# Two transformer layers on one NeuronCore: projections, feed-forward products and gate pairs issued in two pieces around a position's edge

## The chip, the core and the metric

The kernel runs on one core of a Trainium2 chip. The core has five engines with instruction streams of their own: TensorE (PE in the profile; PEld are its weight loads), VectorE (DVE), ScalarE (ACT), GpSimd (POOL) and SyncE (SP, which here only issues DMAs). Each works through its instructions in the order in which they are written and waits on semaphores for the others. The metric is the device time of one execution in microseconds, and less is better.

## The reference

A residual stream `x` of 2048 rows by 128 goes through two attention layers and two feed-forward layers, each behind a layer norm. Both attentions are causal with 16 heads of 8 and a rotation of q and k by position. Cut to what matters:

```python
x = x + attn0(layernorm(x))    # qkv by one matrix, rotation by log_scale and frequencies, causal softmax, w_o
x = x + ffn0(layernorm(x))     # binarised 128->512->128 weights, exact gelu, biases
x = x + attn1(layernorm(x))    # W_q, W_k, W_v, W_o, rotary angles, causal softmax
x = x + ffn1(layernorm(x))     # dequantised: down(silu(x @ w_gate.T) * (x @ w_up.T))
```

## The kernel before

The 2048 rows are four blocks `b` of 512. The work of an attention is cut into units `(l, b, g)`: layer, block of queries and group of four heads, 32 in all (`UNITS`). Every unit is treated in steps of 128 rows. A softmax needs two passes over its scores: a pass that computes them with queries on the partitions and takes row maxima (`maxima` on PE, line 659, with a causal term by line 663; `reduce` on DVE, lines 940 and 947), and, at least six positions after the unit's last maxima, a pass that computes them again with keys on the partitions (`scores`, line 681), exponentiates them on ACT (`exps`, line 1112), masks the diagonal ones on POOL (`mask`, line 1303) and multiplies them by the values two positions later (`product`, line 710).

The whole program is a list of positions (`POSITIONS`, -1 to 355). `plan()` gives each position p at most one step of maxima (`M_AT`), one of exponentials (`E_AT`), one product (`PV_AT`), and a list of side jobs (`SIDE[p]`): layer-norm work, transposes (`xt`, `at`, `out`, `maxt`), projections `q`, `k`, `v`, `proj`, feed-forward products `up` and `down`, and more. Each engine walks the same list. On PE a position has two turns: in turn 0 it issues scores of the first pair of heads, maxima of the first pair, then the early side jobs (`EARLY`, all that PE does), then the first half of the product's columns; in turn 1 the scores and maxima of the second pair and the second half. Where a position has a job of `WHOLE_JOBS`, the product is issued whole in turn 1 (`WHOLE`). Steps whose tiles are 256 columns or narrower do both pairs in turn 0 (`max_merged`, `exp_merged`).

A projection `q` or `k` is two fp32 products of 512 columns into two banks (line 742). A gate pair is `up` of layer 1: the gate product (line 787), then the up product (line 789). A `down` makes two tiles of 128 columns, each a chain of four (layer 0) or three (layer 1) products (line 802).

What these jobs write, and what the maxima write, goes through one ring of two places of two PSUM banks (`m_bank`; `M_USE` numbers the uses in program order). A use waits until the use before the last one has been read by DVE:

```python
def m_bank(use):
    if use >= 2:
        pe.wait_ge(m_read, use - 1)
    return 2 * (use % 2)
```

Scores and the other jobs have a ring of three banks that ACT frees (`e_bank`). Behind a projection `q`: DVE multiplies it by cosines and sines (`turn_pairs`, line 977), which frees the place; POOL splits it into three bf16 terms in five instructions (`split`, lines 545 to 551), and SP copies those to the rows that maxima and scores read. After the last maxima of a unit DVE takes the negative maximum (line 954), POOL splits it in two (`split_max`, job `msplit`, lines 1290 and 1291), PE transposes it two positions later (`turn_max`, job `maxt`, line 721). POOL takes its jobs in the order of `SIDE[p]`. Position 83 holds `q(1,1)`, its split, then `msplit 10`; position 85 holds `k(1,1)`, its split, then `maxt 10`. Positions 203 and 205 are the same for `q(1,3)`, `k(1,3)` and unit 20. Positions 0 and 1 hold `q(0,1)` and `k(0,1)` and no scores; `k(0,1)` is split by DVE and ACT together (lines 920 to 924 and 1141), and its twelve DMAs are issued by ACT (line 562).

Of the kernel before, what the change touches and what calls it, by code (L numbers as in the profile page):

```python
# [13 lines left out]
P = 128  # L14
# [222 lines left out]

def side_jobs(p, early):
    return [job for job in SIDE[p] if (job[0] in EARLY and p >= 0) == early]
# [3 lines left out]
WHOLE = {p for p in POSITIONS if any(job[0] in WHOLE_JOBS for job in SIDE[p])}  # L243
# [100 lines left out]
def build(nc, x_in, w_qkv, w_o0, log_scale, w1, b1, w2, b2, w_q, w_k, w_v, w_o1, w_gate, w_up, w_down, out):  # L344
    ctx = ExitStack()
    with ctx:
# [281 lines left out]
        def tensor(pe):  # L628
# [103 lines left out]
            def project_qk(job):  # L732

                kind, l, b = job
                bank = m_bank(M_USE[job])
                pe.wait_ge(e_read, E_USE["xt", l, b, 0] + 1)
                if l == 0:
                    pe.wait_ge(wqk_ready, 1)
                else:
                    pe.wait_ge(e_read, E_USE["turn", 0] + 1)  # L740
# [39 lines left out]
            def up(job):  # L780
                l, b, c = job[1:]
                pe.wait_ge(e_read, E_USE["xt", l, b, 1] + 1)
                for n in ((1,), (3, 4))[l]:
                    pe.wait_ge(e_read, E_USE["turn", n] + 1)
                if l == 1:
                    bank = m_bank(M_USE[job])
                    pe.matmul(PS[:, bank, :], WGT[:, P * c:P * (c + 1)], XNT[:, :], start=True, stop=True)\  # L787
                      .then_inc(gate_full, 1)
                    pe.matmul(PS[:, bank + 1, :], WUT[:, P * c:P * (c + 1)], XNT[:, :], start=True, stop=True)\
                      .then_inc(m_full, 1)  # L790
# [4 lines left out]
            def down(job):  # L795
                l, b, half = job[1:]
                bank = m_bank(M_USE[job])
                pe.wait_ge(*hidden_done(job))
                pe.wait_ge(e_read, E_USE["turn", (2, 5)[l]] + 1)
                for t in range(2 * half, 2 * half + 2):  # L800
# [3 lines left out]
                last.then_inc(m_full, 1)  # L804
# [21 lines left out]
            def side_job(job):  # L826
# [4 lines left out]
                if job[0] in ("q", "k"):  # L831
                    project_qk(job)
# [8 lines left out]
                if job[0] == "up":  # L841
                    up(job)
                if job[0] == "down":
                    down(job)
# [6 lines left out]
            for p in POSITIONS:  # L851
# [569 lines left out]
```

## Time and profile before

| | |
|---|---|
| median of 3 runs | 1033.15 us (1024.9 to 1037.51) |
| the profiled execution | 1031.72 us, span 1030.0 us |
| granted TensorE clock, mean over the span | 0.937 |
| PE busy | 919.7 us, 89% |
| DVE busy | 782.2 us, 76% |
| ACT busy | 682.1 us, 66% |
| POOL busy | 330.0 us, 32% |

Busy time of PE is the time in which some matmul is in flight; matmuls overlap, so one's duration is longer than what it adds. What an instruction adds is read from the start of one group to the start of the next. In a row of the timeline an idle time stands in brackets, with what ended it.

### The profile page before, as it was taken

To read this page: it belongs to the slowest core of one execution; us is meant where nothing else is said; L and a number is where in the kernel's file an instruction comes from. 1 tells how busy PE (TensorE), PEld (TensorE's weight loads), DVE (VectorE), ACT (ScalarE), POOL (GpSimd) and SP (SyncE) were. 2 spreads that over 40 slices of the span, in tenths; PEclk is the share of its full clock that TensorE was granted. 3 is DMA by queue.
4 is the path that set the end of the run, shared out by engine and by line. 5 is a ranking of instruction groups with operands and counts; after the bars stand their busy time and mean duration, and the time that the engine had idled before them with its cause. 6 is when DMAs were issued, how large, how long until landed. Compare 5 with 4: busy or idle time off the path is not lost.

```text
span 1030.0 us, 20433 instructions
## 1 busy us (share of the span) xinstructions
PE 919.7 (89%) x8093; PEld 328.6 (32%) x8093; DVE 782.2 (76%) x965; ACT 682.1 (66%) x1341; POOL 330.0 (32%) x558
## 2 busy tenths in 40 slices
PE   3379899998989998999999898989999999999985
PEld 1123332433233322332233323323333232333342
DVE  7865866689767898769987777897888879875123
ACT  2135667664756875758878675676887768888751
POOL 7655876351624112442010262510101110010320
PEclk9668989998989998989999999999999999999897
DMA  4221110010002000000000100200000000000000
GB/s 115 63 61 28 36 50 14 1 51 14 2 1 63 2 2 1 1 10 24 2 2 2 33 1 2 63 1 11 3 2 2 1 11 2 2 3 2 2 11 11
DMA packets 22024, 18.17 MB, mean 18 GB/s; under 512 B 2665, under 2 KB 21801, under 8 KB 21929
## 3 DMA queue, kind: packets, MB, share of 16 engines
q1 hardware_dynamic: 19384, 15.21, 5.3%
q10 hardware_dynamic: 2544, 1.65, 0.6%
q8 instruction: 65, 1.06, 0.4%
q14 instruction: 31, 0.25, 0.1%
HBM read 2.76 MB, written 1.05 MB: 4 GB/s over the span
## 4 chain that ended last, share of the span: by engine, by line
PE 60%; DVE 18%; POOL 11%; issue 5%; ACT 4%; ACTq 1%; DMA 0%; POOLq 0%; DVEq 0%
PE ps L710 21%; PE ps L681 13%; DVE max_parts L947 12%; PE ps L659 9%; PE ps L663 4%; PE ps L802 3%; ACT probs L1112 3%; PE ps L742 2%; POOL x_norm L489 2%; PE ps L787 1%; PE ps L792 1%; POOL probs L1303 1%; PE ps L777 1%; POOL ln_tmp L475 1%; PE ps L729 1%
## 5 line engine op out<-in xcount | busy, mean ns | idle before, releaser
L1112 ACT ACTIVATE probs<-ps 128x512 f32<-128x512 f32 (+2 forms) x1152 | 588.8, 574 | 197.1 <-PE ps L681 187.0
L947 DVE TENSOR_REDUCE max_parts<-ps 128x2 f32<-128x1024 f32 (+1 forms) x512 | 586.2, 1185 | 91.8 <-PE ps L659 58.8
L710 PE MATMUL ps<-probs,v_cols 128*32 128x256 f32 (+2 forms) x4136 | 342.2, 410 | 1.6 <-POOL probs L1303 1.5
L659 PE MATMUL ps<-k_rows,q_rows 48*128 48x512 bf16 (+3 forms) x832 | 162.6, 365 | 16.1 <-DVE max_parts L947 10.7
L681 PE MATMUL ps<-q_rows,k_rows 50*128 50x512 bf16 (+3 forms) x832 | 161.6, 359 | 7.7 <-ACT probs L1112 4.8
L1303 POOL TENSOR_SCALAR_AFFINE_SELECT probs<-probs 128x512 f32<-128x512 f32 x128 | 81.3, 637 | 234.3 <-ACT probs L1112 234.1
L710 PEld LDWEIGHTS ps<-probs,v_cols 128*32 128x32 f32 x4136 | 88.0, 109 | 149.6 <-issue 88.7
L681 PEld LDWEIGHTS ps<-q_rows,k_rows 50*128 50x128 bf16 x832 | 43.5, 94 | 184.6 <-ACT probs L1112 137.0
L681 PE MATMUL ps<-q_rows,k_rows_early 50*128 50x512 bf16 (+1 forms) x448 | 96.9, 370 | 4.0 <-ACT probs L1112 2.3
L940 DVE TENSOR_REDUCE max_parts<-ps 128x4 f32<-128x1024 f32 (+1 forms) x64 | 61.2, 957 | 45.5 <-PE ps L663 45.3
L659 PE MATMUL ps<-k_rows_early,q_rows 48*128 48x512 bf16 (+3 forms) x448 | 92.2, 361 | 1.9 <-DVE max_parts L947 1.3
L1290 POOL CAST neg_max_bf<-neg_max 128x16 bf16<-128x16 f32 x32 | 6.7, 211 | 265.1 <-DVE neg_max L954 265.1
L663 PE MATMUL ps<-causal_b,ident_b 128*128 128x128 bf16 x512 | 75.3, 231 | 0.0
L681 PEld LDWEIGHTS ps<-q_rows,k_rows_early 50*128 50x128 bf16 x448 | 26.5, 93 | 96.7 <-ACT probs L1112 66.0
L729 PE MATMUL ps<-ident_f,x_norm 128*128 128x128 f32 x64 | 13.1, 341 | 49.3 <-DVE x_norm L489 35.9
L659 PEld LDWEIGHTS ps<-k_rows,q_rows 48*128 48x128 bf16 x832 | 42.2, 96 | 43.9 <-DVE max_parts L947 24.5
L663 PEld LDWEIGHTS ps<-causal_b,ident_b 128*128 128x128 bf16 x512 | 29.4, 98 | 65.1 <-issue 56.2
L742 PE MATMUL ps<-x_norm_t,w_qk_perm 128*128 128x512 f32 x64 | 38.8, 740 | 2.2 <-DVE max_parts L947 1.4
L474 POOL TENSOR_SCALAR ln_tmp<-ln_mv 128x4 f32<-128x4 f32 x13 | 3.0, 234 | 94.5 <-DVE ln_mv L962 94.2
L1193 ACT ACTIVATE x_norm_t<-ps 128x512 f32<-128x512 f32 x16 | 9.6, 598 | 35.8 <-PE ps L729 35.8
L758 PE MATMUL ps<-ident_f,o_t 128*128 128x128 f32 x128 | 21.2, 290 | 12.0 <-DVE max_parts L947 7.9
L1191 ACT ACTIVATE neg_max_rows<-ps 8x512 bf16<-8x512 bf16 x32 | 18.4, 573 | 15.4 <-PE ps L721 15.4
(191 smaller groups left out, 744.8 us busy)
## 6 DMA issues: line engine op xcount, KB each, us to landing
q_rows<-qs_terms SPq DMA_DIRECT2D x96, 64.0 KB
k_rows<-ks_terms SPq DMA_DIRECT2D x48, 64.0 KB
k_rows<-ks_terms ACTq DMA_DIRECT2D x24, 64.0 KB
k_rows_early<-ks_terms SPq DMA_DIRECT2D x24, 64.0 KB
x_res<-in_L_attn_x SPq DMA_DIRECT2D x4, 256.0 KB, 6.7
q_rows<-neg_max_rows SPq DMA_DIRECT2D x64, 4.0 KB
out_x<-x_res SPq DMA_DIRECT2D x4, 256.0 KB, 2.3
w_t<-in_L_ffn_w SPq DMA_DIRECT2D x2, 256.0 KB, 3.9
```

The costliest lines, as they stand in the source:

```text
L659: last = pe.matmul(PS[:, bank + e, at:at + w], Q[rows, b, 2 * g + pair, P * q:P * (q + 1)], k[rows, 2 * g + pair, 0:w], start=True, stop=( ...
L663: last = pe.matmul(PS[:, bank + e, at + w - P:at + w], IDB[:, :], CM[:, :], start=False, stop=True)
L681: last = pe.matmul(PS[:, bank, at:at + BLK - q0], k[rows, 2 * g + pair, P * (kt % TPB):P * (kt % TPB + 1)], Q[rows, b, 2 * g + pair, q0:BL ...
L710: last = pe.matmul(PS[32 * j:32 * (j + 1), O_BANK, q0 + lo:q0 + hi], VX[:, l, kt, v:v + 32], PR[:, s, at + lo:at + hi], start=(kt == 0 and ...
L729: last = pe.transpose(PS[:, bank, P * t:P * (t + 1)], XN[:, t, :], IDF[:, :])
L742: last = pe.matmul(PS[:, bank + n, :], WQK[:, l, (0, 2)[kind == "k"] + n, :], XNT[:, :], start=True, stop=True)
L758: last = pe.transpose(PS[:, bank, P * q:P * (q + 1)], OT[:, P * q:P * (q + 1)], IDF[:, :])
L802: last = pe.matmul(PS[:, bank, P * (t % 2):P * (t % 2 + 1)], HT[:, c, P * t:P * (t + 1)], (W2T, WDT)[l][:, c, :], start=(c == 0), stop=(c ...
L940: dve.tensor_reduce(MX[:, c, q, :].rearrange("p (r e) -> p e r", e=2), PS[:, 2 * (use % 2):2 * (use % 2) + 2, 0:2 * w] .rearrange("p e (r ...
L947: dve.tensor_reduce(MX[:, c, q, 2 * pair:2 * pair + 2], PS[:, 2 * (use % 2):2 * (use % 2) + 2, 0:w], AX.X, ALU.max).then_inc(m_read, 1)
L1112: act.activation(PR[:, slot + i, 0:w_all], PS[:, E_BANK0 + use % E_BANKS, 0:w_all], ACT.Exp, scale=SCALE)\
L1303: pool.affine_select(out=v, in_=v, compare_op=ALU.is_ge, fill=0.0, base=0, pattern=pattern, channel_multiplier=-1).then_inc(masked, 1)
```

## The change

A job is "in two" if it is a `q`, `k`, `down` or a gate pair and its position and the next both have maxima. There are 32 of them; another 12 (the two projections of position -1, and gate pairs and downs of the last two blocks, from position 334) stay as they were. Piece 0 is the first product (q, k), the gate product, or the first tile (down); it holds the waits. Piece 1 is the rest, with the signal that the job is full. PE now issues piece 0 in turn 1, behind the second maxima and ahead of the product's second half, and piece 1 at the next position, behind the first scores and ahead of the first maxima. As these jobs no longer count for `WHOLE`, 30 of the 32 positions issue their product in two halves again (135 and 227 have another job that keeps it whole). On DVE and ACT the job moves behind the position's second maxima and exponentials, since `side_jobs(p, True)` no longer has it; its place in the ring moves accordingly.

```diff
+def in_two(p, job):
+    return p in M_AT and p + 1 in M_AT and (job[0] in ("q", "k", "down") or job[0] == "up" and job[1] == 1)
+
 def side_jobs(p, early):
-    return [job for job in SIDE[p] if (job[0] in EARLY and p >= 0) == early]
-WHOLE = {p for p in POSITIONS if any(job[0] in WHOLE_JOBS for job in SIDE[p])}
+    return [job for job in SIDE[p] if (job[0] in EARLY and p >= 0 and not in_two(p, job)) == early]
+
+def pieces(p):
+    return [job for job in SIDE[p] if in_two(p, job)]
+
+WHOLE = {p for p in POSITIONS if any(job[0] in WHOLE_JOBS and not in_two(p, job) for job in SIDE[p])}
...
-            def project_qk(job):
+            def project_qk(job, parts):
...
-                for n in range(2):
+                for n in parts:
                     last = pe.matmul(PS[:, bank + n, :], WQK[:, l, (0, 2)[kind == "k"] + n, :], XNT[:, :],
                                      start=True, stop=True)
-                last.then_inc(m_full, 1)
+                if 1 in parts:
+                    last.then_inc(m_full, 1)
...
                     if e_now and (turn == 0 or not exp_merged(*e_now)):
                         for pair in ((0, 1) if exp_merged(*e_now) else (turn,)):
                             scores(*e_now, pair)
+                    if turn == 0 and p >= 0:
+                        for job in pieces(p - 1):
+                            side_job(job, (1,))
                     if m_now and (turn == 0 or not max_merged(*m_now)):
                         maxima(*m_now, (0, 1) if max_merged(*m_now) else (turn,))
                     if turn == 0:
                         for job in side_jobs(p, True):
                             side_job(job)
+                    else:
+                        for job in pieces(p):
+                            side_job(job, (0,))
                     if pv_now:
                         product(*pv_now, turn, p in WHOLE)
                 for job in side_jobs(p, False):
-                    side_job(job)
+                    if not in_two(p, job):
+                        side_job(job)
```

`up` and `down` get the same `parts` (gate and up product, first and second tile). Two places of PE and one of DVE show what this does to the order. PE at the edge of positions 83 and 84 before, where `q(1,1)` stands: L681 scores, L659 and L663 maxima, L742 the projection, L710 products.

```order
L681 MATMUL ps<-q_rows,k_rows 128x512 x2
L659 MATMUL ps<-k_rows,q_rows 128x512 x2
L663 MATMUL ps<-causal_b,ident_b 128x128 x2
L742 MATMUL ps<-x_norm_t,w_qk_perm 128x512 x2
L681 MATMUL ps<-q_rows,k_rows 128x512 x2
L659 MATMUL ps<-k_rows,q_rows 128x512 x2
L663 MATMUL ps<-causal_b,ident_b 128x128 x2
L710 MATMUL ps<-probs,v_cols 32x512 x4
```

PE at the same place now (L690 scores, L668 and L672 maxima, L753 the projection, L719 products):

```order
L668 MATMUL ps<-k_rows,q_rows 128x512 x2
L672 MATMUL ps<-causal_b,ident_b 128x128 x2
L719 MATMUL ps<-probs,v_cols 32x256 x4
L690 MATMUL ps<-q_rows,k_rows 128x512 x2
L668 MATMUL ps<-k_rows,q_rows 128x512 x2
L672 MATMUL ps<-causal_b,ident_b 128x128 x2
L753 MATMUL ps<-x_norm_t,w_qk_perm 128x512
L719 MATMUL ps<-probs,v_cols 32x256 x4
L690 MATMUL ps<-q_rows,k_rows 128x512 x2
L753 MATMUL ps<-x_norm_t,w_qk_perm 128x512
L668 MATMUL ps<-k_rows,q_rows 128x512 x2
L719 MATMUL ps<-probs,v_cols 32x256 x4
```

The projection left its place between the first maxima and the second scores; its first half stands behind the second maxima, its second half in position 84 behind the first scores, and the product is in two halves.

PE at position 85 before, two positions later, where `k(1,1)` stands ahead of the transpose of the maxima (L721):

```order
L681 MATMUL ps<-q_rows,k_rows 128x512 x2
L659 MATMUL ps<-k_rows,q_rows 128x512 x2
L742 MATMUL ps<-x_norm_t,w_qk_perm 128x512 x2
L721 MATMUL ps<-ident_b,neg_max_bf 8x128 x4
L681 MATMUL ps<-q_rows,k_rows 128x512 x2
L659 MATMUL ps<-k_rows,q_rows 128x512 x2
L710 MATMUL ps<-probs,v_cols 32x512 x4
```

PE at position 85 now (L730 is the transpose):

```order
L690 MATMUL ps<-q_rows,k_rows 128x512 x2
L668 MATMUL ps<-k_rows,q_rows 128x512 x2
L730 MATMUL ps<-ident_b,neg_max_bf 8x128 x4
L719 MATMUL ps<-probs,v_cols 32x256 x4
L690 MATMUL ps<-q_rows,k_rows 128x512 x2
L668 MATMUL ps<-k_rows,q_rows 128x512 x2
L753 MATMUL ps<-x_norm_t,w_qk_perm 128x512
L719 MATMUL ps<-probs,v_cols 32x256 x4
L690 MATMUL ps<-q_rows,k_rows 128x384 x2
L753 MATMUL ps<-x_norm_t,w_qk_perm 128x512
```

The transpose, which stood behind the whole of `k`, stands right behind the first maxima, ahead of all of `k`.

DVE at the start of the positions, 0 to 3, before: L947 and L940 are row maxima, L977 the multiplication of a projection, L920 the first step of the split of `k(0,1)`.

```order
L947 TENSOR_REDUCE max_parts<-ps 128x2
L977 TENSOR_TENSOR qs_turned<-ps,cos_sin 128x1024
L947 TENSOR_REDUCE max_parts<-ps 128x2 x2
L977 TENSOR_TENSOR ks_turned<-ps,cos_sin 128x1024
L947 TENSOR_REDUCE max_parts<-ps 128x2
L920 TENSOR_TENSOR ks_turned<-ks_turned 128x512
```

DVE at the same place now (L973, L1003 and L946 in their stead):

```order
L973 TENSOR_REDUCE max_parts<-ps 128x2 x2
L1003 TENSOR_TENSOR qs_turned<-ps,cos_sin 128x1024
L973 TENSOR_REDUCE max_parts<-ps 128x2 x2
L1003 TENSOR_TENSOR ks_turned<-ps,cos_sin 128x1024
L946 TENSOR_TENSOR ks_turned<-ks_turned 128x512
```

Each multiplication moved behind one more reduction, and the split of `k(0,1)` follows its multiplication directly.

## Rows read from the trace of the kernel before

**Rows 1.** The page's part 1: busy time, share, instructions of each engine

```profile
PE 919.7 (89%) x8093; PEld 328.6 (32%) x8093; DVE 782.2 (76%) x965; ACT 682.1 (66%) x1341; POOL 330.0 (32%) x558
```

**Rows 2.** Waits of PE: line, what for, us in total, times, longest

```profile
PE ps L659 <- DVE max_parts L947: 12.0, 24, 2.4
PE ps L721 <- POOL neg_max_bf L1291: 4.5, 2, 3.1
```

**Rows 3.** Timeline of PE, plain position 94: start, us, instruction

```profile
340.45 0.38 PE L659 MATMUL ps<-k_rows,q_rows 48*128 48x512 bf16 x2
340.76 0.64 PE L710 MATMUL ps<-probs,v_cols 128*32 128x256 f32 x8
341.34 0.41 PE L681 MATMUL ps<-q_rows,k_rows 50*128 50x512 bf16 x2
...
342.47 0.39 PE L681 MATMUL ps<-q_rows,k_rows 50*128 50x512 bf16 x2
```

**Rows 4.** Timeline of PE, position 83, to the start of position 84

```profile
309.26 0.38 PE L659 MATMUL ps<-k_rows,q_rows 48*128 48x512 bf16 x2
...
309.69 1.94 PE L742 MATMUL ps<-x_norm_t,w_qk_perm 128*128 128x512 f32 x4
311.56 0.39 PE L681 MATMUL ps<-q_rows,k_rows 50*128 50x512 bf16 x2
...
312.31 1.07 PE L710 MATMUL ps<-probs,v_cols 128*32 128x512 f32 x8
313.31 0.39 PE L681 MATMUL ps<-q_rows,k_rows 50*128 50x512 bf16 x2
```

**Rows 5.** Timeline of DVE, position 83

```profile
309.89 1.22 DVE L947 TENSOR_REDUCE max_parts<-ps 128x2 f32<-128x1024 f32 x1 [0.53 <-PE ps L663]
311.66 1.23 DVE L977 TENSOR_TENSOR qs_turned<-ps,cos_sin 128x1024 f32<-128x1024 f32 x1 [0.55 <-PE ps L742]
```

**Rows 6.** Timeline of POOL, positions 83 to 85

```profile
313.04 1.26 POOL L545 TENSOR_TENSOR qs_turned<-qs_turned 128x512 f32<-128x512 f32 x1 [7.20 <-DVE qs_turned L977]
...
318.35 0.22 POOL L1291 TENSOR_TENSOR neg_max_bf<-neg_max,neg_max_bf 128x16 bf16<-128x16 f32 x1
```

**Rows 7.** Timeline of PE, position 85

```profile
316.71 1.98 PE L742 MATMUL ps<-x_norm_t,w_qk_perm 128*128 128x512 f32 x4 [0.54 <-DVE max_parts L947]
318.71 0.38 PE L721 MATMUL ps<-ident_b,neg_max_bf 128*8 128x128 bf16 x4
```

**Rows 8.** Timeline of POOL, positions 203 to 205

```profile
643.74 1.27 POOL L545 TENSOR_TENSOR qs_turned<-qs_turned 128x512 f32<-128x512 f32 x1 [1.74 <-DVE qs_turned L977]
...
649.06 0.22 POOL L1291 TENSOR_TENSOR neg_max_bf<-neg_max,neg_max_bf 128x16 bf16<-128x16 f32 x1
```

**Rows 9.** Timeline of PE, position 205

```profile
649.42 0.38 PE L721 MATMUL ps<-ident_b,neg_max_bf 128*8 128x128 bf16 x4 [1.44 <-POOL neg_max_bf L1291]
```

**Rows 10.** Timeline of PE, position 189, a transpose behind a long wait

```profile
592.23 0.89 PE L729 MATMUL ps<-ident_f,x_norm 128*128 128x128 f32 x4 [2.48 <-POOL x_norm L489]
```

**Rows 11.** Window behind it: us, busy PE, PEld, DVE, ACT, POOL, granted clock, DMA

```profile
592.00:596.00 4.00, 3.69 (x20) 1.01 (x20) 1.23 (x1) 1.73 (x4) 2.54 (x4) 0.57 0.00 0
```

**Rows 12.** Timeline of DVE, position 0: the multiplication of q(0,1)

```profile
46.52 1.22 DVE L977 TENSOR_TENSOR qs_turned<-ps,cos_sin 128x1024 f32<-128x1024 f32 x1
```

**Rows 13.** Chain that ended last, stretch 44 to 90: start, us, what

```profile
48.92 3.79 PE ps L742 x4
...
54.83 0.61 DVE ks_turned L920
...
73.83 0.58 PE ps L721 x4
```

**Rows 14.** Timeline of PE, position 32, behind ACT's sines and two table loads

```profile
145.04 0.39 PE L681 MATMUL ps<-q_rows,k_rows 50*128 50x512 bf16 x1 [1.77 <-ACT probs L1112]
```

**Rows 15.** Timeline of PE, position 79, the transpose of a unit's output

```profile
296.94 0.63 PE L758 MATMUL ps<-ident_f,o_t 128*128 128x128 f32 x4 [0.46 <-ACT o_t L1124]
...
298.51 0.39 PE L659 MATMUL ps<-k_rows,q_rows 48*128 48x512 bf16 x2 [0.62 <-ACT probs L1112]
```

More of the change, by code:

```diff
@@ L778, in project_attention, with up @@
                 last.then_inc(m_full, 1)
-            def up(job):
+            def up(job, parts):
                 l, b, c = job[1:]
-                pe.wait_ge(e_read, E_USE["xt", l, b, 1] + 1)
-                for n in ((1,), (3, 4))[l]:
-                    pe.wait_ge(e_read, E_USE["turn", n] + 1)
+                if 0 in parts:
+                    pe.wait_ge(e_read, E_USE["xt", l, b, 1] + 1)
+                    for n in ((1,), (3, 4))[l]:
+                        pe.wait_ge(e_read, E_USE["turn", n] + 1)
                 if l == 1:
[L786 to L790, printed above, removed]
+                    bank = 2 * (M_USE[job] % 2)
+                    if 0 in parts:
+                        m_bank(M_USE[job])
+                        pe.matmul(PS[:, bank, :], WGT[:, P * c:P * (c + 1)], XNT[:, :], start=True, stop=True)\
+                          .then_inc(gate_full, 1)
+                    if 1 in parts:
+                        pe.matmul(PS[:, bank + 1, :], WUT[:, P * c:P * (c + 1)], XNT[:, :], start=True, stop=True)\
+                          .then_inc(m_full, 1)
                 else:
@@ L793, in up, with down @@
                       .then_inc(e_full, 1)
-            def down(job):
+            def down(job, parts):
                 l, b, half = job[1:]
[L797 to L800, printed above, removed]
+                bank = 2 * (M_USE[job] % 2)
+                if 0 in parts:
+                    m_bank(M_USE[job])
+                    pe.wait_ge(*hidden_done(job))
+                    pe.wait_ge(e_read, E_USE["turn", (2, 5)[l]] + 1)
+                for t in (2 * half + part for part in parts):
                     for c in range(CHUNKS[l]):
@@ L803, in down @@
                                          (W2T, WDT)[l][:, c, :], start=(c == 0), stop=(c == CHUNKS[l] - 1))
-                last.then_inc(m_full, 1)
+                if 1 in parts:
+                    last.then_inc(m_full, 1)
             def spread(job):
@@ L824, in turn_weights, with side_job @@
                 last.then_inc(e_full, 1)
-            def side_job(job):
+            def side_job(job, parts=(0, 1)):
                 if job[0] == "maxt":
@@ L831, in side_job @@
                 if job[0] in ("q", "k"):
-                    project_qk(job)
+                    project_qk(job, parts)
                 if job[0] == "v":
@@ L841, in side_job @@
                 if job[0] == "up":
-                    up(job)
+                    up(job, parts)
                 if job[0] == "down":
-                    down(job)
+                    down(job, parts)
                 if job[0] == "turn":
```

14 lines of the change are left out of this document (8 added, 6 removed).

## The prediction

> **What bounds the kernel now.** I read the page's busy shares first [rows 1]. PE is in flight 89% of the span, but matmuls overlap, so the share alone proves nothing. The timeline of PE in a plain position settles it [rows 3]: from one set of scores to the next there are 1.13 us (341.34 to 342.47), made of maxima 0.31 (340.45 to 340.76), half a product 0.58 (340.76 to 341.34) and scores, the rest, 0.24, with no idle time between them. A reduction takes 1.22 us by itself and nearly the same pitch, so DVE is close behind PE there. In a position with a side job PE is clearly the one. In position 83 [rows 4] the projection adds 1.87 us (309.69 to 311.56), PE again has no idle time, and DVE waits twice, 0.53 us for the first maxima and 0.55 us for the projection [rows 5]. So what this change can save is only time in which PE waits. That is little: 12.0 us for DVE in 24 waits, 2.4 of them in one wait at the start, and 4.5 us for POOL's split of the maxima [rows 2].
>
> **The change part by part.** The number of matmuls of each job stays. Ahead of each part stands what I add to the profiled execution's own time, 1031.7 us, which is 1.5 us under the median of the runs shown.
>
> *Products in two halves, +5.5.* The whole product of position 83 costs 1.00 us (312.31 to 313.31) [rows 4]; two halves cost 2 x 0.58, and one more change from maxima to product 0.31 instead of about 0.22 [rows 3]: 1.16 + 0.09 - 1.00 = 0.24 us. Of the 30 positions that go back to halves three have no product and four have one of 128 columns, which is one piece anyway. 23 x 0.24 = 5.5. Nothing hides it, since PE has no idle time there.
>
> *The piece waits for the first reduction, +5.* A side job used to take the ring place of the position before. Now it is the third use of its own position and takes the place of the first maxima, so PE waits until DVE has reduced them. In position 83 the new order would be: first maxima 309.26, product half 309.69, scores 310.27, maxima 310.5, piece 0 ready at 310.9. DVE's first reduction ends at 309.89 + 1.22 = 311.1 [rows 4, 5]. That is 0.2 us of wait. Where the half product in front is missing (merged steps, 128 columns) it is 0.2 + 0.58 = 0.8 at most, and where one piece follows another it is around 0.5, since the multiplication of the first delays the reduction. Behind PE's wait stand the product's second half and the next scores, and ACT waits for those. With 27 jobs outside the start and the cases below, 27 x 0.2 = 5.4 is the even estimate; some fall where the clock is low and PE is late anyway, so I take 5. Bounds: 0 and 27 x 0.55 = 15.
>
> *Two transposes of maxima now wait for POOL, +7.5.* In position 83 the end of `q` moves behind piece 0 (311.1 to 312.05), a product half, the next scores and piece 1: to 313.8 instead of 311.56, 2.2 us later. DVE's multiplication, POOL's five instructions and, behind them in POOL's queue, the split of unit 10's maxima shift with it: POOL started at 313.04 and ended at 318.57 [rows 6], now 320.8. PE needs that at the transpose of position 85. Before, all of `k` stood in front of it and covered the chain to the last tenth (PE started the transpose at 318.71 without a wait [rows 7]). Now `k` stands behind it, and PE comes there at 313.8 + maxima 0.31, product 0.58, scores and maxima 0.53, product 0.58, scores and maxima 0.53 = 316.3, and waits 4.5 us. Against the old order the transpose is 2.2 us later and 2.0 us of `k` are still to do: 4.2, less 0.4 that the two parts above have counted, 3.8. Positions 203 and 205 have the same pattern: POOL from 643.74 to 649.28 [rows 8], where PE waited 1.44 us already [rows 9]. It becomes 651.5, the transpose 2.1 later, `k` undone: 4.1 - 0.4 = 3.7. In other places the transpose and the projections are not so close, or POOL is done early.
>
> *The clock behind those two waits, +3.4.* Behind a wait of 2.48 us [rows 10] the next 4 us ran at a granted clock of 0.57 of 2.4 GHz, most of it at the lower level, 1.2 GHz [rows 11]: 4 x 0.43 = 1.7 us each. Bounds: 0, and double.
>
> *The start, +1.6.* Positions 0 and 1 have no scores. `k(0,1)` is on the chain that ended last: product 48.92 to 52.71, first step of its split 54.83, then ACT's DMAs and, at 73.83, a transpose of maxima [rows 13]. DVE's first reduction ends as the multiplication of `q(0,1)` starts, 46.52 [rows 12]. Before, `q` had been issued ahead of it; now its place is free only then. At the speed of rows 13 (3.79 for two products that take 1.87 in rows 4) it ends at 50.4. Multiplication and first reduction of position 1 last till 52.6, only then `k` may start, and ends at 54.5 (upper level) or 56.4 (lower). With 1.2 for its multiplication the split starts at 55.8 to 57.6 instead of 54.83: +1.0 to +2.8.
>
> *Position 32, +1.4.* PE waits there for ACT until 145.04 [rows 14], with all of `k(0,3)` issued before. Now only half a product is in front: 1.97 later work less 0.58.
>
> *What it gives back, -3.7.* In positions 79 and 199 the transpose of a unit's output waits 0.46 us for ACT's copy and the next maxima 0.62 [rows 15]; now the second piece of `down` lies in front of it: -2.2. Of the short waits for DVE [rows 2] I take 1.5 as gone, those where a job came right behind a late second reduction.
>
> Sum: 5.5 + 5 + 7.5 + 3.4 + 1.6 + 1.4 - 3.7 = 20.7, so 1031.7 + 20.7 = 1052 us. DMAs are the same ones; those of q and k rows leave about 2 us later, and no position needs them soon, apart from those of `k(0,1)` above.
>
> **The rivals.** *POOL is not late.* If the transposes find their splits ready, their wait and the clock's loss fall away, and 1052 - 10.9 = 1041 remains. For it: only two places carry 10.9 us. Against it: POOL's queue is in order and its start follows the multiplication within 0.2 us in both.
>
> *It gets faster.* The mechanism: PE is not the engine that paces, and the position's DVE waits are what costs. Then DVE goes straight from the first reduction to the second, the job's product is ready when DVE is, and one of the two waits of rows 5 goes: 32 x 0.54 = 17 us, 1014 us. It decides from the point at which the half step of PE can shrink under 1.13 us. The page "Trainium Kernel Development and Optimization" of the Trainium skill speaks for it (section Performance Expectations): matmul busy time says little on how near TensorE is to its limit, the share of weight loads says more, and that share is 32% here [rows 1]. By that rule PE has room and this rival is the result; by the rows' pitch it has none. Against the rival: PE's starts in position 83 follow each other at the same steps as in a plain one.
>
> *The ring binds everywhere.* With waits of 0.5 us at each piece (15 instead of 5), the clock's loss doubled and the start at its upper bound: 1052 + 10 + 3.4 + 1.2 = 1067 us.
>
> **How the numbers follow.** The forecast, 1043 to 1062 us: 0.60. POOL not late, 1034 to 1043: 0.22. Faster, 1000 to 1030: 0.06, half of it beyond 2%. The ring everywhere, 1062 to 1075: 0.12. The range that leaves out 2 in 10 is 1036 to 1064. About 2% is what a measurement of this kernel can tell from no change; against the median of 1033.15 that is 1053.8 above and 1012.5 below. The forecast lies close under the upper limit, so I split it: 0.28 of its 0.60 beyond. Slower by over 2%: 0.28 + 0.12 = 0.40. Faster by over 2%: 0.03. Within: 0.57.
>
> **What would show it.** Right: in the new profile the transpose of maxima waits for POOL's split 4 to 5 us at two places, and a window of low clock follows each; product halves in nearly all positions; the first piece of `q` waits some tenths for a reduction; the output transposes of two positions no longer wait; the split of `k(0,1)` starts after 55.8. Wrong: the sum of PE's waits for DVE falls, the half steps of PE fall under 1.13 us, or the transposes start without a wait.

## The result: slower by 2.8%, and the profile after

| | before | after |
|---|---|---|
| median of 4 runs each, us | 1035.33 | 1061.66 |
| ratio to before, 95% interval | | 1.0279 [1.0229, 1.0329] |
| profiled execution: time, span, us | 1031.72, 1030.0 | 1060.67, 1058.9 |
| mean granted TensorE clock, share of 2.4 GHz | 0.937 | 0.924 |

The profiled executions differ by 28.9 us; the prediction had 20.7. All ratios compare executions in the fast state, and one execution of the kernel before in the series of g1_halves, of 2203.66 us, is outside them. The page's part 1 of the changed kernel answers [rows 1]:

```profile
PE 938.0 (89%) x8269; PEld 333.1 (31%) x8269; DVE 781.0 (74%) x965; ACT 682.8 (64%) x1341; POOL 330.0 (31%) x558
```

PE is in flight 18.3 us longer for the same arithmetic (176 more instructions, all of them from 22 products that now come in halves, 8 more each), part of it at the lower clock; the other engines differ by at most 1.2 us. The waits of PE (line, what for, us in total, times, longest) answer [rows 2]:

```profile
PE ps L730 <- POOL neg_max_bf L1317: 12.3, 3, 5.0
...
PE ps L770 <- DVE max_parts L973: 9.0, 17, 0.7
PE ps L668 <- DVE max_parts L973: 8.6, 25, 0.7
PE ps L690 <- ACT probs L1138: 8.4, 6, 3.1
PE ps L753 <- DVE max_parts L973: 5.2, 5, 3.9
```

Two more rows of the kernel before, beside them:

```profile
PE ps L758 <- DVE max_parts L947: 7.9, 15, 0.7
...
PE ps L742 <- DVE max_parts L947: 1.4, 4, 0.5
```

The wait for POOL grew from 4.5 to 12.3 us. The waits of maxima for DVE fell from 12.0 to 8.6, but those of the projections grew from 1.4 to 5.2, of which 3.9 are one wait at the start, and those of the output transposes from 7.9 to 9.0. Over all lines, PE's waits for a reduction sum to 26.8 us before and 29.5 after. Timeline of PE in position 83, beside [rows 4]:

```profile
318.31 0.39 PE L690 MATMUL ps<-q_rows,k_rows 50*128 50x512 bf16 x2
318.54 0.38 PE L668 MATMUL ps<-k_rows,q_rows 48*128 48x512 bf16 x2
318.85 0.29 PE L672 MATMUL ps<-causal_b,ident_b 128*128 128x128 bf16 x2
319.07 0.64 PE L719 MATMUL ps<-probs,v_cols 128*32 128x256 f32 x8
319.64 0.39 PE L690 MATMUL ps<-q_rows,k_rows 50*128 50x512 bf16 x2
319.87 0.38 PE L668 MATMUL ps<-k_rows,q_rows 48*128 48x512 bf16 x2
320.18 0.29 PE L672 MATMUL ps<-causal_b,ident_b 128*128 128x128 bf16 x2
320.45 1.13 PE L753 MATMUL ps<-x_norm_t,w_qk_perm 128*128 128x512 f32 x2
321.51 0.64 PE L719 MATMUL ps<-probs,v_cols 128*32 128x256 f32 x8
322.08 0.39 PE L690 MATMUL ps<-q_rows,k_rows 50*128 50x512 bf16 x2
322.40 1.12 PE L753 MATMUL ps<-x_norm_t,w_qk_perm 128*128 128x512 f32 x2
323.46 0.39 PE L668 MATMUL ps<-k_rows,q_rows 48*128 48x512 bf16 x2
```

Each piece occupies PE for 1.06 us (320.45 to 321.51, 322.40 to 323.46): 2.12 for the two, where both together took 1.87. The step from scores to the second piece is 0.32 us (322.08 to 322.40), from scores to maxima 0.24 in [rows 3].

The POOL chain, beside [rows 6] and [rows 8]: first and last instruction of each.

```profile
324.94 1.27 POOL L554 TENSOR_TENSOR qs_turned<-qs_turned 128x512 f32<-128x512 f32 x1 [8.87 <-DVE qs_turned L1003]
...
330.25 0.22 POOL L1317 TENSOR_TENSOR neg_max_bf<-neg_max,neg_max_bf 128x16 bf16<-128x16 f32 x1
...
666.06 1.26 POOL L554 TENSOR_TENSOR qs_turned<-qs_turned 128x512 f32<-128x512 f32 x1 [4.25 <-DVE qs_turned L1003]
...
671.36 0.22 POOL L1317 TENSOR_TENSOR neg_max_bf<-neg_max,neg_max_bf 128x16 bf16<-128x16 f32 x1
```

What PE does then, beside [rows 7] and [rows 9], and a window of 4 us about each transpose (columns as in [rows 11]; the first opens 1.1 us ahead of its transpose, the second 0.3):

```profile
330.61 0.47 PE L730 MATMUL ps<-ident_b,neg_max_bf 128*8 128x128 bf16 x3 [4.25 <-POOL neg_max_bf L1317]
...
671.73 0.48 PE L730 MATMUL ps<-ident_b,neg_max_bf 128*8 128x128 bf16 x3 [4.99 <-POOL neg_max_bf L1317]
```

```profile
329.50:333.50 4.00, 2.89 (x17) 1.22 (x18) 0.44 (x1) 1.47 (x3) 0.89 (x3) 0.50 0.35 98
671.40:675.40 4.00, 3.67 (x18) 1.22 (x18) 1.23 (x1) 1.67 (x3) 0.78 (x2) 0.50 0.36 100
```

In both windows the granted clock is 0.50, the lower level (1.2 GHz), behind a PE that stood for over 4 us. With the start of every position on PE in both traces, worked out from the order of its instructions, the difference can be laid out (us, after less before):

| positions | forecast | measured |
|---|---|---|
| up to 12 (start) | +1.6 | +2.4 |
| 32 | +1.4 | +0.3 |
| 85 and 205 | 7.5 + 3.4 = +10.9 | +9.5 |
| 47 others, of a job or right behind one | 5.5 + 5 - 3.7 = +6.8 | +17.6 |
| all others, 288 | 0 | +0.2 |

Its sum is 30.0; it ends where the last position starts, and the span goes on behind it. Of the fourth line, 1.16, 1.06 and 1.45 us lie in positions 86, 206 and 33, where the second pieces of `k` from 85, 205 and 32 now stand. Counted with the stalls, the first two make 11.7 us for the 10.9 forecast; position 32 with the third comes to 1.8 for 1.4. Then 13.9 us in 44 positions remain beside the forecast of 6.8. That is where the sum falls short.

### The profile page after: what moved, and what is told of

Read it like the earlier page. It is cut to its first block, busy times and chain, and to the rows that moved or that the text cites. A ratio compares the mean times of both kernels' runs of the same rounds, so it can differ in the third digit from the quotient of the medians.

```text
span 1058.9 us, 20785 instructions
## 1 busy us (share of the span) xinstructions
PE 938.0 (89%) x8269; PEld 333.1 (31%) x8269; DVE 781.0 (74%) x965; ACT 682.8 (64%) x1341; POOL 330.0 (31%) x558
## 4 chain that ended last, share of the span: by engine, by line
PE 62%; DVE 19%; POOL 10%; issue 5%; ACT 3%; ACTq 1%; DMA 0%; POOLq 0%; DVEq 0%
PE ps L719 22%; PE ps L690 14%; DVE max_parts L973 12%; PE ps L668 9%; PE ps L672 4%; PE ps L753 3%; PE ps L820 3%; ACT probs L1138 2%; POOL x_norm L498 1%; PE ps L802 1%; PE ps L805 1%; PE ps L808 1%; PE ps L789 1%; PE ps L738 1%; DVE ks_turned L1003 1%
## 5 line engine op out<-in xcount | busy, mean ns | idle before, releaser
L973 DVE TENSOR_REDUCE max_parts<-ps 128x2 f32<-128x1024 f32 (+1 forms) x512 | 585.4, 1185 | 97.6 <-PE ps L668 65.4
L719 PE MATMUL ps<-probs,v_cols 128*32 128x256 f32 (+2 forms) x4312 | 348.2, 401 | 1.8 <-POOL probs L1329 1.6
L668 PE MATMUL ps<-k_rows,q_rows 48*128 48x512 bf16 (+3 forms) x832 | 164.9, 368 | 12.4 <-DVE max_parts L973 7.4
L690 PE MATMUL ps<-q_rows,k_rows 50*128 50x512 bf16 (+3 forms) x832 | 164.1, 365 | 8.6 <-ACT probs L1138 6.1
L719 PEld LDWEIGHTS ps<-probs,v_cols 128*32 128x32 f32 x4312 | 92.5, 110 | 161.0 <-issue 98.4
L690 PE MATMUL ps<-q_rows,k_rows_early 50*128 50x512 bf16 (+1 forms) x448 | 97.0, 371 | 4.1 <-ACT probs L1138 2.3
L690 PEld LDWEIGHTS ps<-q_rows,k_rows 50*128 50x128 bf16 x832 | 43.7, 94 | 178.5 <-ACT probs L1138 130.0
L668 PE MATMUL ps<-k_rows_early,q_rows 48*128 48x512 bf16 (+3 forms) x448 | 92.6, 365 | 1.4 <-DVE max_parts L973 1.3
L672 PE MATMUL ps<-causal_b,ident_b 128*128 128x128 bf16 x512 | 75.7, 232 | 0.0
L668 PEld LDWEIGHTS ps<-k_rows,q_rows 48*128 48x128 bf16 x832 | 42.3, 96 | 51.2 <-DVE max_parts L973 19.3
L690 PEld LDWEIGHTS ps<-q_rows,k_rows_early 50*128 50x128 bf16 x448 | 26.2, 93 | 95.5 <-ACT probs L1138 67.7
L672 PEld LDWEIGHTS ps<-causal_b,ident_b 128*128 128x128 bf16 x512 | 29.5, 98 | 64.3 <-issue 55.1
L753 PE MATMUL ps<-x_norm_t,w_qk_perm 128*128 128x512 f32 x64 | 43.8, 787 | 6.0 <-DVE max_parts L973 5.2
L770 PE MATMUL ps<-ident_f,o_t 128*128 128x128 f32 x128 | 21.5, 293 | 12.3 <-DVE max_parts L973 9.0
```

Source lines behind the costliest of these rows:

```text
L668: last = pe.matmul(PS[:, bank + e, at:at + w], Q[rows, b, 2 * g + pair, P * q:P * (q + 1)], k[rows, 2 * g + pair, 0:w], start=True, stop=( ...
L672: last = pe.matmul(PS[:, bank + e, at + w - P:at + w], IDB[:, :], CM[:, :], start=False, stop=True)
L690: last = pe.matmul(PS[:, bank, at:at + BLK - q0], k[rows, 2 * g + pair, P * (kt % TPB):P * (kt % TPB + 1)], Q[rows, b, 2 * g + pair, q0:BL ...
L719: last = pe.matmul(PS[32 * j:32 * (j + 1), O_BANK, q0 + lo:q0 + hi], VX[:, l, kt, v:v + 32], PR[:, s, at + lo:at + hi], start=(kt == 0 and ...
L770: last = pe.transpose(PS[:, bank, P * q:P * (q + 1)], OT[:, P * q:P * (q + 1)], IDF[:, :])
L973: dve.tensor_reduce(MX[:, c, q, 2 * pair:2 * pair + 2], PS[:, 2 * (use % 2):2 * (use % 2) + 2, 0:w], AX.X, ALU.max).then_inc(m_read, 1)
```

## The experiments

Ratios are to the kernel before in the same series, whose medians were 1032.2 to 1035.4 us. Differences between two runs are given by their medians; where the runs are of different series they hold only to a microsecond or two. Figures of single positions are of each run's profiled execution.

| run | edit | us | ratio, 95% interval |
|---|---|---|---|
| e1_whole | product whole | 1074.27 | 1.0389 [1.0335, 1.0442] |
| e2_msplit | maxima's split first on POOL | 1055.05 | 1.0206 [1.0154, 1.0258] |
| e3_behind | first piece behind the product | 1062.01 | 1.0268 [1.0206, 1.0329] |
| e4_late | whole job behind second maxima | 1050.10 | 1.0160 [1.0110, 1.0210] |
| f1_late_msplit | e4 and e2 | 1037.08 | 1.0027 [0.9994, 1.0059] |
| f3_apart | e4, pieces apart in the position | 1056.19 | 1.0209 [1.0155, 1.0264] |
| e6_before_msplit | before, split first on POOL | 1027.77 | 0.9932 [0.9905, 0.9960] |
| e7_qk | pieces for q and k only | 1058.69 | 1.0213 [1.0158, 1.0268] |
| g1_halves | before, products in halves | 1033.34 | 1.0005 [0.9978, 1.0031] |
| g2_not_there | no pieces at 83, 85, 203, 205 | 1052.71 | 1.0194 [1.0133, 1.0255] |
| e8_ffn | pieces for down and gate only | 1044.85 | 1.0118 [1.0043, 1.0193] |
| h1_late_some | f1, 5 jobs as before | 1036.86 | 1.0027 [0.9985, 1.0068] |

### POOL's order: e2_msplit, g2_not_there, e6_before_msplit

```diff
 SIDE, M_AT, E_AT, PV_AT, POSITIONS = plan()
+for p in POSITIONS:
+    SIDE[p].sort(key=lambda job: job[0] != "msplit")
```

> The changed kernel, but POOL takes the split of a unit's maxima ahead of the split of a projection of the same position (positions 83 and 203). Theory A: the waits of the two transposes at positions 85 and 205 (4.25 and 4.99 us in the changed kernel's profile) vanish, and with them the low clock behind them: 2 x 3.8 + 3.4 = 11 us faster, about 1051; PE's time in positions 85 and 205 falls from about 10 to under 5 us each. Rival B: the waits are only shifted, since the split of q now comes later and k behind it: under 3 us faster, 1059 or more. Rival C: the waits vanish but the low clock stays: 7.5 us faster, 1054.

The sort does more than the expectation names: it puts every split of maxima first in its position, so on POOL it also passes, among others, the cosines and the norm of position 7 and the cubes of 71 and 191. The run is 7.3 thousandths under the changed kernel, 6.6 us by the medians. Timeline of PE in position 85:

```profile
325.13 0.39 PE L670 MATMUL ps<-k_rows,q_rows 48*128 48x512 bf16 x2
325.45 0.33 PE L732 MATMUL ps<-ident_b,neg_max_bf 128*8 128x128 bf16 x3
```

The transposes no longer wait and positions 85 and 205 are 5.7 and 6.5 us shorter: 12.2 together, of which the run shows half. Its time is near the 1054 of rival C, but not by C's mechanism: from 325.45 on the granted clock is 1.00 for 6 us. The 288 positions whose work did not change are 7.9 us longer in this trace. The same edit on the kernel before:

> The kernel before with the split of the maxima moved ahead of the turned q and k on POOL, and nothing else. In its trace the transpose of position 205 waits 1.44 us and that of position 85 0.57 us at most, so if POOL's order gains only where a transpose is late, this gives 1 to 2 us: 1031.5 to 1033 beside 1033.6. If it gains 6 us or more here too (1028 or less), then its gain on the changed kernel says nothing about the change, and the theory that the pieces made POOL late falls.

It gained 0.7% there as well. By the condition on record the theory of the late POOL would fall, but the condition was set wrongly: I had counted the waits of 1.44 and 0.57 us and passed over the 3.1 us that [rows 2] give as the longest. That is the transpose of position 9 of the kernel before, whose split stands behind the cosines and the norm of position 7:

```profile
73.83 0.58 PE L721 MATMUL ps<-ident_b,neg_max_bf 128*8 128x128 bf16 x4 [3.10 <-POOL neg_max_bf L1291]
```

Position 9 became 3.1 us shorter and position 10 gave 1.8 back; 205 gained 1.5. The rest of the 7.7 us lies in positions in which no such wait was taken away, the largest parts by the trace in those that had run at the lower clock (30, 32, 77, 129); why they run at the upper one now stays open. So e2_msplit alone does not show that the pieces made POOL late. The direct run is this, POOL's order untouched:

```diff
-    return p in M_AT and p + 1 in M_AT and (job[0] in ("q", "k", "down") or ...)
+    return p in M_AT and p + 1 in M_AT and p not in (83, 85, 203, 205) and (...)
```

> The changed kernel without pieces at four positions: the projections of q and k at 83, 85, 203 and 205 stay as in the kernel before, the other 28 jobs are in two pieces; POOL's order is not touched. The run with the split of the maxima ahead gained 6.6 us on the changed kernel but as much on the kernel before (7.7), which left open whether the pieces made POOL late at all. Theory A (they did, there): positions 85 and 205 go back from 9.79 and 10.10 us to 5.0 and 5.4, which is 9.5, and four jobs less are 2.3 (0.58 each by the other positions): the ratio to before falls from 1.028 by 0.011, 1049 to 1052 us beside 1035.4, and the wait for POOL at the transposes is 4.5 us in total, not 12.3. Rival: the lateness stands on the general shift of the two queues and not on those four jobs: only the 2.3 us, 1059 or more.

```profile
329.58 1.98 PE L753 MATMUL ps<-x_norm_t,w_qk_perm 128*128 128x512 f32 x4 [0.55 <-DVE max_parts L973]
331.59 0.38 PE L730 MATMUL ps<-ident_b,neg_max_bf 128*8 128x128 bf16 x4
```

Positions 85 and 205 fell from 9.79 and 10.10 to 5.01 and 5.39 us, the very figures of before, 86 and 206 by the 1.16 and 1.06 of the second pieces, and the wait for POOL to "4.5, 2". In the trace that is theory A to the tenth. The median, 1052.7, stands just above what A expected, and its interval, up to 1.0255, still takes in the rival's 1059; so it is the trace that decides between them. The unchanged positions are 9.0 us longer in this trace, whose execution took 5.9 us more than the median.

### What the pieces themselves cost: e4_late, f3_apart

```diff
-                    if turn == 0 and p >= 0:
-                        for job in pieces(p - 1):
-                            side_job(job, (1,))
...
                         for job in pieces(p):
-                            side_job(job, (0,))
+                            side_job(job, (0, 1))
```

> The changed kernel, but the whole job stands behind the second maxima and nothing is left for the next position: moved, not split. The two products of a projection back to back take 1.87 us in the kernel before, and two pieces 1.06 each plus 0.1 for one more change of kind in the changed one. Theory D (the split itself costs 0.3 us or more per job): 8 to 10 us faster than 1061.7, 1052 to 1054. Rival E (what costs is the place behind the second maxima: ring wait, product halves, POOL late): within 3 us of the changed kernel, apart from about 1 us that POOL is earlier at two positions.

11.6 us faster than the changed kernel, more than the 8 to 10 of theory D, with all its other parts, the wait for POOL of 11.2 us among them. PE's busy time fell from 938.0 to 926.7. But here the place changes too. f3_apart leaves the whole job's place and parts the two products within the position:

```diff
                         for job in pieces(p):
-                            side_job(job, (0, 1))
+                            side_job(job, (0,))
                     if pv_now:
                         product(*pv_now, turn, p in WHOLE)
+                    if turn == 1:
+                        for job in pieces(p):
+                            side_job(job, (1,))
```

> The kernel with whole jobs behind the second maxima (1050.1 us), with one thing changed back: the second half of each of the 32 jobs is issued behind the product of the same position, so that the two halves are apart again, but within one position, with no position's end, no scores and no first reduction between them. Theory D (parting two products of a job costs in itself, 0.30 us for each of 32 jobs, as positions 51 to 54, 83 to 84, 222 to 224 show between the two traces: +0.86 and -1.16): 1050.1 + 9.6 = 1059.7 us, 1057 to 1062, with busy time of PE up by 8 to 11 us on 926.7. Rival E (what cost was the place in the next position, between the scores and the maxima, by the pair of banks and by the maxima that start later): within 2.5 us of 1050, and PE busy near 927.

+6.1 us by the medians and 5.1 by the ratios, whose intervals overlap: between the two expectations and nearer to D. PE in position 83, e4_late and then f3_apart, from the job to the next scores:

```profile
317.22 1.98 PE L753 MATMUL ps<-x_norm_t,w_qk_perm 128*128 128x512 f32 x4
319.13 0.64 PE L719 MATMUL ps<-probs,v_cols 128*32 128x256 f32 x8
319.71 0.39 PE L690 MATMUL ps<-q_rows,k_rows 50*128 50x512 bf16 x2
```

```profile
317.18 1.12 PE L753 MATMUL ps<-x_norm_t,w_qk_perm 128*128 128x512 f32 x2
318.23 0.64 PE L719 MATMUL ps<-probs,v_cols 128*32 128x256 f32 x8
318.80 1.12 PE L753 MATMUL ps<-x_norm_t,w_qk_perm 128*128 128x512 f32 x2
319.86 0.39 PE L690 MATMUL ps<-q_rows,k_rows 50*128 50x512 bf16 x2
```

2.49 us against 2.68, with the same 12 instructions, no wait and the upper clock: parting costs 0.19, and 0.20 in positions 222 to 224. Times 32 that is 6.2 us. So near the measured step it comes by luck, since the waits for POOL also grew by 1.0 (12.2 instead of 11.2): what the rows show is the price of one job, not the whole step. Across the end of the position the second piece also stands between scores and maxima (0.32 instead of 0.24 us). Between e4_late and the changed kernel that makes 0.31 for the job of positions 51 and 52 and as much for 203 and 204 (0.59 and 0.87 over the kernel before against 0.28 and 0.56). At 0.30 for each of 32 jobs it is 9.6 of the 11.6 us.

### Halves and the wait for the reduction: g1_halves, e1_whole, e3_behind

g1_halves takes from the change the set WHOLE alone (`in_two` is defined as there); the jobs stay as before:

```diff
-WHOLE = {p for p in POSITIONS if any(job[0] in WHOLE_JOBS for job in SIDE[p])}
+WHOLE = {p for p in POSITIONS if any(job[0] in WHOLE_JOBS and not in_two(p, job) for job in SIDE[p])}
```

> The kernel before with one part of the change alone: the product of probabilities and values is issued in two halves in the positions in which the change does so (30 positions leave the set of the whole ones, 23 of them have a product that has halves); every job stays whole and ahead of it as before. This is the first term of the prediction, 23 x 0.24 = 5.5 us: 1034.6 + 5.5 = 1040.1 us, 1038 to 1042; between the traces the same step is read as 0.28 in positions 222 to 224 and 275 (6.4 us, 1041). Rival, after the run with the whole product behind the pieces, which was 12.6 us slower and not 5.5 faster: the halves let the scores come earlier and cost nothing, 1036.5 or less.

No difference that can be told (-2.3 to +3.2 us): the term of 5.5 us is too large. In its trace two halves do take 1.14 us for 1.00, but the step from maxima to product, which I had priced at another 0.09, is not paid twice, since the first half follows the job directly. The products in halves are 22, not the 23 of the prediction: five positions, not four, have one of 128 columns. 22 x 0.14 = 3.1 us, just under the upper end of the interval. e1_whole does the reverse on the changed kernel:

```diff
-WHOLE = {p for p in POSITIONS if any(job[0] in WHOLE_JOBS and not in_two(p, job) for job in SIDE[p])}
+WHOLE = {p for p in POSITIONS if any(job[0] in WHOLE_JOBS for job in SIDE[p])}
```

> The changed kernel, but the positions of the 32 jobs issue their product whole again, behind piece 0. Theory A (the sum of the prediction): product halves cost 0.24 us in 23 positions, so this is 5.5 us faster than the changed kernel's 1061.7, about 1056. Rival B (piece 0 waits for DVE's first reduction, which in the changed kernel is 0.74 us at position 137): without a product half in turn 0 PE comes to piece 0 0.58 us earlier and waits that much longer, so nothing is gained or up to 0.34 us per job is lost, 1062 to 1071.

12.6 us slower, beyond the 1071 that rival B allowed and against theory A. PE in position 203, the first piece:

```profile
669.71 0.29 PE L672 MATMUL ps<-causal_b,ident_b 128*128 128x128 bf16 x2
670.77 1.13 PE L753 MATMUL ps<-x_norm_t,w_qk_perm 128*128 128x512 f32 x2 [0.78 <-DVE max_parts L973]
```

With no half product in front the piece waits 0.78 us for the first reduction (0.21 in the changed kernel), the prediction's 0.8. So that mechanism is real, and the half product covers it. In the 47 positions PE's idle time grew by 6.3 us and their time by 7.3; the other positions are 5.1 longer, at the lower clock. e3_behind gives the piece still more cover:

```diff
-                    else:
-                        for job in pieces(p):
-                            side_job(job, (0,))
                     if pv_now:
                         product(*pv_now, turn, p in WHOLE)
+                    if turn == 1:
+                        for job in pieces(p):
+                            side_job(job, (0,))
```

> The changed kernel, but piece 0 stands behind the product's second half, not ahead of it, so DVE has 0.58 us more for the first reduction. Rival B of the ring (piece 0 waits for the first reduction, some tenths to 0.74 us at each of about 27 places): the waits go, about 8 us faster, 1054. Theory A (the work on PE and two waits for POOL are what costs, the ring wait 0.2 each): 0 to 5 us faster, 1057 to 1062, and the two waits for POOL grow by about 0.6 us each.

The same time as the changed kernel, as theory A had it; the waits for POOL did not grow as it expected (12.3 us again). The 47 positions are 3.2 us shorter, 2.1 of it idle time of PE: no more was to be had. The unchanged ones are 5.9 longer, and nothing of it reached the end.

### By kind of job: e7_qk and e8_ffn

```diff
-... and (job[0] in ("q", "k", "down") or job[0] == "up" and job[1] == 1)
+... and job[0] in ("q", "k") and (job[0] in ("q", "k", "down") or ...)
```

> The change for projections of q and k alone: 14 jobs in two pieces; the 12 down products and the 6 gate pairs stay as in the kernel before. Read position by position between the traces of before and after, the stretches with projections hold about 22 to 25 of the 29 us (start 2.3, positions 14 to 17 0.9, 30 to 33 2.9, 51 to 54 1.5, 82 to 88 8.3, 136 to 138 2.4, 203 to 206 6.9, less or more by stretches of low clock), those with down and gate products 5 to 9. So 1033.6 + 22 = 1055.6 us, 1053 to 1058. Rival: the cost goes with the number of split jobs and what stands out is chance of the clock: 14 of 32 jobs, 13 of 29 us, 1046 or less.

```diff
+... and job[0] in ("up", "down") and (job[0] in ("q", "k", "down") or job[0] == "up" and job[1] == 1)
```

> The change for the feed-forward part alone: 12 down products and 6 gate pairs in two pieces, projections as before. By positions between before and after their stretches hold +1.0 (45 to 47), -0.5 (77 to 80), -1 (129 to 131), +2.1 (197 to 199), +3.3 (222 to 228) and +2.8 (270 to 276): 7.7 us, so 1034.6 + 7.7 = 1042 us, 1039 to 1045; with the run of the projections alone at 1.0213 the two shares add to the whole, 1.028. Rival: 18 of 32 jobs carry 18/32 of 28.9 us, 16 us, 1050 or more; then the projections' share was not what their run showed and the shares don't add.

+2.13% and +1.18%. For the projections that is the 22 us expected and not the rival's 13. For the others it is 12 us where 7.7 were expected and 16 by the rival; the interval holds both, so this run does not decide. The sum of the two, 3.3%, does not contradict 2.8%. The 14 projections carry more since both stalls and the start hang on them.

### A form that gains? f1_late_msplit and h1_late_some

f1 has the edits of e4_late and e2_msplit.

> The changed kernel with both edits that gained on their own: each of the 32 jobs issued whole behind the second maxima (that gave 1050.1 us, 11.6 less than the changed kernel), and the split of the maxima put ahead of the turned q and k on POOL (that gave 1055.1, 6.6 less). In the trace of the first of these the two transposes of maxima still wait 3.7 and 4.3 us for POOL. If the two gains are of different work, as the theory has it (one takes the separation of two products away, the other POOL's order), they add: 1050.1 - 6.6 = 1043.5 us, 1041 to 1046, and no wait for POOL at the transposes above 0.5 us. Rival: behind the second maxima the turned q and k come later on POOL, so that the maxima now delay them and the next scores wait for k instead: less than 3 us gained, 1047 or more. All other differences to the kernel before that are left in this one, halves of the product (about 0.28 us in each of 23 positions, 6.4 us) and the first positions (2 to 3 us), would make up the rest of the 10 us to 1033.6.

1037.1: they add, and 6 us more than that. In its trace positions 85 and 205 are 11.0 us shorter than in e4_late. It is level with the kernel before, and 1% over the kernel before with the same order on POOL. h1 leaves the jobs of positions 0, 1, 14, 30 and 32 as before:

> The form of the change that came nearest to the kernel before (jobs whole behind the second maxima, the split of the maxima ahead on POOL: 1037.1 us, ratio 1.0027), and the jobs of positions 0, 1, 14, 30 and 32 left as in the kernel before. Between the traces of this form and of the kernel before with the same order on POOL (0.9932, 1027.8 us), positions up to 12 hold +1.8 us and position 32 +3.1; with 0.1 to 0.3 for 14 and 30 that is 5.3 us: ratio 1.0027 - 0.0051 = 0.9976, 0.994 to 1.001. If the form gains anything of its own it is at or under 0.993, since then only the other 27 jobs differ from the better kernel; the theory that the place behind the second maxima gains nothing, but costs 0.1 to 0.3 us for each job, says 0.996 to 0.999. Rival: the start and position 32 cost nothing once the clock is looked at, and it stays at 1.0027.

1.0027 again, the rival's figure, though the interval reaches down to 0.9985 and into the expected range. In the trace the start and position 32 are 1.5 and 1.9 us shorter, and the unchanged positions 3.9 longer. No form of the change ran clearly under the kernel before; the one that did, e6_before_msplit at 0.9932, has nothing of it.

## Why the prediction was right in part and wrong in its sum

**PE paces, so nothing is gained.** Right. The half step of PE in position 94 is 1.13 us still (358.31 to 359.44). The prediction gave a falling sum of PE's waits for DVE as a sign against it. At the maxima they fell, from 12.0 to 8.6 us, but over all lines they rose, from 26.8 to 29.5: the waits moved and did not go. The rival "It gets faster" rested on the Trainium skill, page "Trainium Kernel Development and Optimization", section Performance Expectations: the share of weight loads says more on how near TensorE is to its limit than that of matmuls. Here that share was 32% before and 31% after, and yet the steps of PE set the pace and the time rose by 28.9 us; as a sign of room for this change the share did not hold.

**"The number of matmuls of each job stays."** The step that failed. The count stays, the time does not. Parted from its twin, a product of 512 columns takes 1.06 us instead of 0.935, and standing between scores and maxima adds 0.08 to 0.10. With 0.30 for each of the 27 jobs outside the start and the stalls that is 8 us for which the sum held nothing; the rows of f3_apart and e4_late show it. Without these 8 us the forecast lay just under a change of 2%, with them it would have been 1060, beyond it. The price stood in the trace of before, where the layer with one product of this size issues it alone (position 193):

```profile
605.98 1.13 PE L792 MATMUL ps<-x_norm_t,w_t 128*128 128x512 f32 x2
607.04 0.39 PE L721 MATMUL ps<-ident_b,neg_max_bf 128*8 128x128 bf16 x4
```

607.04 - 605.98 = 1.06 us; 2 x 1.06 - 1.87 = 0.25 for each job could have been in the sum. Why a product that stands alone takes longer no run here shows.

**Product halves, +5.5.** Too large: +0.5 us measured alone (-2.3 to +3.2). **The piece waits for the first reduction, +5.** The mechanism is right (0.78 us without the half in front), its size not: with the half there position 83 pays 0.06 (0.27 from the causal product to the piece, where position 222 takes 0.21 without a wait), because my order gave too little to maxima and causal products (0.43 and 0.4 us to what follows them, where the trace has 0.53 and 0.58). PE's idle time in the 47 positions rose by 1.2 us in all, what was given back counted in. **Given back, -3.7.** The transpose of position 79 waits 0.19 and the maxima 0.16, beside 0.46 and 0.62 in [rows 15]:

```profile
307.61 0.66 PE L770 MATMUL ps<-ident_f,o_t 128*128 128x128 f32 x4 [0.19 <-DVE x_res L1058]
...
308.74 0.39 PE L668 MATMUL ps<-k_rows,q_rows 48*128 48x512 bf16 x2 [0.16 <-DVE max_parts L973]
```

1.5 us for the two positions, not 2.2. So the 44 positions sum to about 3.1 (halves, at most) + 8 (parting) + 1.2 (waits) + 2.5 to 4 (27 times: the first piece starts 0.21 to 0.27 us after the causal product, the whole job of before 0.12) = 14.8 to 16.3 where 13.9 were measured. With the 0.5 that g1_halves measured for the halves it is 12.2 to 13.7, so the account closes to about 2 us and no better. The last of these terms was not in the prediction's sum either. Halves and waits together came to 4.3 and not 6.8; that this other term makes up for it is luck. The clock can hold little of it: in the 47 positions PE had the lower clock for 27.8 us and not 23.9, which is 2.0 us of lost time at most.

**Two transposes wait for POOL, +7.5, and the clock behind, +3.4.** Right. POOL starts 6.63 us after the position's scores (318.31 to 324.94), 2.6 later than before (4.01), 2.2 forecast; PE waits 4.25 and 4.99 us, 4.5 forecast for the first and 4 to 5 for both; the clock is 0.50 behind both. With positions 86 and 206 it is 11.7 us for 10.9, and in the trace of g2_not_there exactly that is gone.

**The start, +1.6, and position 32, +1.4.** The chain that ended last, beside [rows 13]:

```profile
52.49 3.26 PE ps L753 x4
...
57.03 0.70 DVE ks_turned L946
...
76.28 0.59 PE ps L730 x4
```

The split of k(0,1) starts at 57.03 instead of 54.83: +2.2, within +1.0 to +2.8. In position 32 the wait grew from 1.77 us [rows 14] to 3.12, as the mechanism says (+1.35 for 1.4):

```profile
149.46 0.39 PE L690 MATMUL ps<-q_rows,k_rows 50*128 50x512 bf16 x1 [3.12 <-ACT probs L1138]
```

The position itself grew only by 0.3, since the second product of `k` has left it for position 33, which grew by 1.45: 1.8 together.

**The clock as a whole** was not in the sum beyond the two stalls. The mean went from 0.937 to 0.924. If all the missing clock were lost time it would be 1058.9 x 0.076 = 80.5 us against 1030.0 x 0.063 = 64.9: up to 15.6 us of the 28.9, and less in truth, as part of it passes while PE waits.

## What to carry to other kernels

Before splitting a group of back-to-back products, price each part from a place in the trace where such a product stands alone, and the step from its new neighbours; on an engine that paces, a few tenths for each of 30 jobs are more than the waits that the split can fill. Follow the later end of a moved job through every in-order queue behind it: a small split of maxima queued behind five POOL instructions cost 4 to 5 us twice. And look first at that queue: putting the short, urgent instructions ahead gained 0.7% with no change on PE (interval 0.4 to 1.0%).

## What the runs showed that I had not expected

The granted clock moved time between positions whose work is the same in all kernels. In the 288 such positions, the time above the shortest seen of each adds up to 17.4 us in the trace of e6_before_msplit, 17.8 in before, 18.0 in after, and 26.0 in e2_msplit and 27.0 in g2_not_there. One such place is position 103, the transpose of an output, in the kernel before and in e2_msplit; the waits of PE there are the same:

```profile
361.60 0.66 PE L758 MATMUL ps<-ident_f,o_t 128*128 128x128 f32 x4 [0.57 <-DVE max_parts L947]
```

```profile
372.08 0.65 PE L772 MATMUL ps<-ident_f,o_t 128*128 128x128 f32 x4 [0.57 <-DVE max_parts L975]
```

Yet the windows of 6 us from the start of the position read 1.00 and 0.73 for the granted clock:

```profile
359.90:365.90 6.00, 5.17 (x41) 1.57 (x44) 5.66 (x8) 4.88 (x10) 0.00 (x0) 1.00 0.02 4
```

```profile
370.40:376.40 6.00, 5.17 (x25) 1.19 (x24) 4.43 (x6) 3.58 (x8) 0.00 (x0) 0.73 0.01 1
```

So a stall taken away in one place (12.2 us in e2_msplit) may show as 6.6 us at the end, and here the traces priced a step well only in positions that ran at the same clock in both. What decides whether such a place falls stays open.
